# Moving a decoder's second LayerNorm into the self-attention loop, some pairs behind

**Trace summary.** One profiled execution on the slowest core, in us unless ns is written; L12 is line 12 of the kernel. 1 busy time (PEld: TensorE's weight loads), 2 busy tenths in 40 slices (PEclk: granted clock), 3 DMA queues, 4 the chain that ended last, 5 costly groups with the idle time before them and its releaser, 6 DMA issues. The chain is left out here.

```text
span 1585.1 us, 83126 instructions
## 1 busy us (share of the span) xinstructions
PE 1332.6 (84%) x34523; PEld 1212.1 (76%) x34523; DVE 1126.3 (71%) x4638; ACT 761.3 (48%) x2223; POOL 430.9 (27%) x1193
## 2 busy tenths in 40 slices
PE   1627777777756999999999999999999999929997
PEld 1416666666635899999999999999999999829996
DVE  4878888888884676777776677677667677636664
ACT  1427777777732444444444444444444444415553
POOL 0000000000001133333333333333333333324444
PEclk9769999999967999999999999999999999959999
DMA  7000000000034000000000000000000000022332
GB/s 252 1 1 3 3 4 2 3 3 3 3 107 142 9 19 17 19 19 18 19 19 20 16 19 18 20 20 19 18 18 17 20 19 20 11 84 77 95 94 60
DMA packets 42253, 52.60 MB, mean 33 GB/s; under 512 B 5754, under 2 KB 33788, under 8 KB 41752
## 3 DMA queue, kind: packets, MB, share of 16 engines
q1 hardware_dynamic: 35232, 32.77, 7.2%
q0 software_dynamic: 5344, 12.66, 2.3%
q10 hardware_dynamic: 1304, 1.86, 0.3%
HBM read 28.31 MB, written 19.42 MB: 30 GB/s over the span
## 5 line engine op out<-in xcount | busy, mean ns | idle before, releaser
L447 POOL TENSOR_TENSOR X<-X,yv 128x128 f32<-128x128 f32 x64 | 29.4, 459 | 411.4 <-DVE yv L657 411.4
L1049 PE MATMUL sc_ab<-h_a,KH 128*128 128x48 f16 (+2 forms) x4096 | 123.2, 183 | 2.2 <-DVE h_a L1386 2.2
L1049 PE MATMUL sc_ab<-h_b,KH 128*128 128x48 f16 (+2 forms) x4096 | 123.3, 182 | 0.5 <-issue 0.5
L1099 PEld LDWEIGHTS mx_ab<-pmv_b,VH 128*128 128x128 f16 x4096 | 107.1, 96 | 16.2 <-DVE pmv_b L1429 16.2
L976 PE MATMUL z_a<-h_a,WL 128*128 128x64 f16 x2304 | 112.1, 193 | 7.4 <-DVE h_a L1378 1.9
L1099 PE MATMUL mx_ab<-pmv_b,VH 128*128 128x16 f16 x4096 | 113.0, 169 | 5.2 <-DVE pmv_b L1429 0.4
L976 PE MATMUL z_b<-h_b,WL 128*128 128x64 f16 x2304 | 112.0, 193 | 5.7 <-DVE h_b L1378 0.4
L1122 ACT ACTIVATE gt_a<-z_a,sc 128x256 f32<-128x256 f32 x128 | 60.8, 475 | 115.4 <-PE z_a L976 115.4
L1049 PEld LDWEIGHTS sc_ab<-h_a,KH 128*128 128x128 f16 x4096 | 113.2, 96 | 2.3 <-DVE h_a L1386 2.3
L1049 PEld LDWEIGHTS sc_ab<-h_b,KH 128*128 128x128 f16 x4096 | 113.3, 96 | 0.8 <-issue 0.7
L1099 PE MATMUL mx_ab<-pmv_a,VH 128*128 128x16 f16 x4096 | 112.3, 169 | 0.4 <-DVE pmv_a L1429 0.2
(11 more groups left out here) (294 smaller groups left out, 3734.6 us busy)
## 6 DMA issues: line engine op xcount, KB each, us to landing
xr<-sorted_x SPq DMA_DIRECT2D x71, 129.0 KB, 2.1
XT<-in_ctxT SPq DMA_DIRECT2D x1, 4096.0 KB, 13.4
x_scratch<-X SPq DMA_DIRECT2D x1, 4096.0 KB, 16.0
x1r<-x_scratch SPq DMA_DIRECT2D x64, 64.0 KB, 1.8
X<-in_w SPq DMA_DIRECT2D x1, 2048.0 KB, 9.1
sorted_x<-zt SPq DMA_DIRECT2D x12, 129.0 KB, 3.3
out<-ys,xr POOLq DMA_INDIRECT x71
sorted_x<-TOK,slot POOLq DMA_INDIRECT x64, 2.9
```

What stands on the lines that cost most here:

```text
L447: nc.gpsimd.tensor_tensor(xrow, xrow, yv[:, 1 - u, :, :].rearrange("p (g a) d -> p a g d", g=4), ALU.add).then_inc(g_x1, 1)
L1049: mm = nc.tensor.matmul(A.S[:, WIDE * n:WIDE * n + streamed(n)], KH[:, k, pair * P:(pair + 1) * P], A.h[1][:, 2 * n:2 * n + streamed(n) // ...
L1099: mm = nc.tensor.matmul(A.M[:, WIDE * n:WIDE * (n + 1)], VH[:, k, pair, :], A.pm[:, 2 * n:2 * n + WIDE // 2, :].rearrange("p b k -> p (b k)"),
```

**Old kernel.**

- time, median of 3 runs: 1586.23 us (1584.63 to 1587.09)
- the profiled execution's own time: 1586.78 us
- its span in the profile: 1585.1 us
- TensorE (PE) busy: 1332.6 us, 84% of the span
- VectorE (DVE) busy: 1126.3 us, 71%
- ScalarE (ACT) busy: 761.3 us, 48%
- GpSimd (POOL) busy: 430.9 us, 27%
- 300 to 400 us (attention): TensorE, VectorE, ScalarE, GpSimd busy: 73.11, 87.20, 73.41, 9.18 us
- 460 to 470 us (second LayerNorm): the same: 7.00, 10.00, 3.84, 0.00 us
- granted TensorE clock in these two stretches: 0.95, 0.50 of full speed

**Task.**

```python
# x: [128, 64, 128] float32, ctx_1024: [128, 64, 128]
x = x + self_attention(layernorm(x), Wq, Wk, Wv)      # 16 heads of 8, one K and V head of 8 for all
x = x + recurrence(layernorm(x), ctx_1024, ...)       # two LSTM layers with cross-attention, 64 time steps
x = x + experts(layernorm(x), ...)                    # 8 experts, top 1

def layernorm(x, eps=1e-05):
    m = mean(x, -1); v = var(x, -1)
    return (x - m) / sqrt(v + eps)
```

**Patch.** The third block goes. Its work is done in the steps of the attention loop, which gets six more: in step i VectorE aggregates the statistics of pair i-2, GpSimd takes the root of four pairs in every fourth step (as a power of -0.5 with one Newton step) and normalises pair i-6, TensorE transposes that pair into the second bank of psT after its other work, and VectorE writes the two halves of XT of pair i-7. TensorE waits for the second half before it writes that bank again. SyncE stores X in eight parts of eight pairs.

```diff
@@ -393,6 +393,13 @@
             pv = sb("pv", [P, 2 * P])
             rden = sb("rden", [P, NH])
             yv = sb("yv", [P, 2, NH, DK])
+            x1n = sb("x1n", [P, 2, D])
+            x1_mv = sb("x1_mv", [P, NPAIR, 2])
+            x1_rs = sb("x1_rs", [P, NPAIR])
+            ve4 = sb("ve4", [P, 4])
+            yr4 = sb("yr4", [P, 4])
+            yu4 = sb("yu4", [P, 4])
+            mh4 = sb("mh4", [P, 4])
             psSc = ps("psSc", [P, 4, 512])
             psQ = ps("psQ", [P, 512])
             psK = ps("psK", [P, 512])
@@ -427,25 +434,72 @@
             v_y = sem("v_y")
             g_x1 = sem("g_x1b")
             v_x1st = sem("v_x1st")
+            v_ag2 = sem("v_ag2")
+            g_mh = sem("g_mh")
+            g_r2 = sem("g_r2")
+            g_rs2 = sem("g_rs2")
+            g_x1n = sem("g_x1n")
...
 
             with nc.Block() as block:
+                @block.sync
+                def _(sync):
+                    x1w = x1_dram.rearrange("(n two) t d -> (two t) n d", two=2)
+                    for n in range(0, NPAIR, 8):
+                        sync.wait_ge(g_x1, n + 8)
+                        sync.dma_start(x1w[:, n:n + 8, :], Xp[:, n:n + 8, :]).then_inc(s_x1, 16)
+                    sync.wait_ge(s_x1, 16 * NPAIR // 8)
+
                 @block.gpsimd
                 def _(pool):
+                    pool.memset(mh4[:, :], -0.5).then_inc(g_mh, 1)
+                    pool.wait_ge(g_mh, 1)
+
+                    def x1_rstd(q):
+
+                        k = 6 * q
+                        pool.wait_ge(v_ag2, 4 * q + 4)
+                        pool.tensor_scalar(ve4[:, :], x1_mv[:, 4 * q:4 * q + 4, 1], EPS, None, ALU.add).then_inc(g_r2, 1)
+                        pool.wait_ge(g_r2, k + 1)
+                        pool.tensor_tensor(yr4[:, :], ve4[:, :], mh4[:, :], ALU.pow).then_inc(g_r2, 1)
+                        pool.wait_ge(g_r2, k + 2)
+                        pool.tensor_scalar(ve4[:, :], ve4[:, :], -0.5, None, ALU.mult).then_inc(g_r2, 1)
+                        pool.wait_ge(g_r2, k + 3)
+                        pool.tensor_tensor(yu4[:, :], yr4[:, :], yr4[:, :], ALU.mult).then_inc(g_r2, 1)
+                        pool.wait_ge(g_r2, k + 4)
+                        pool.tensor_tensor(yu4[:, :], yu4[:, :], ve4[:, :], ALU.mult).then_inc(g_r2, 1)
+                        pool.wait_ge(g_r2, k + 5)
+                        pool.tensor_scalar(yu4[:, :], yu4[:, :], 1.5, None, ALU.add).then_inc(g_r2, 1)
+                        pool.wait_ge(g_r2, k + 6)
+                        pool.tensor_tensor(x1_rs[:, 4 * q:4 * q + 4], yr4[:, :], yu4[:, :], ALU.mult).then_inc(g_rs2, 1)
+
                     def step(i, u):
+                        if has(i - 6):
+                            n = i - 6
+                            pool.wait_ge(g_rs2, n // 4 + 1)
+                            wait(pool, p_x1t, n - 1)
+                            pool.tensor_scalar(x1n[:, n % 2, :], Xp[:, n, :], x1_mv[:, n, 0:1], x1_rs[:, n:n + 1],
+                                               ALU.subtract, ALU.mult).then_inc(g_x1n, 1)
                         if has(i - 1):
                             n = i - 1
                             pool.wait_ge(v_y, n + 1)
                             xrow = X[:, bass.ds(n * D, D)].rearrange("p (a g d) -> p a g d", a=QA, g=4)
                             nc.gpsimd.tensor_tensor(xrow, xrow, yv[:, 1 - u, :, :].rearrange("p (g a) d -> p a g d", g=4),
                                                     ALU.add).then_inc(g_x1, 1)
+                        if has(i - 2) and i % 4 == 1:
+                            x1_rstd((i - 2) // 4)
+
                     run_steps(pool, step)
 
                 @block.tensor
@@ -494,6 +548,8 @@
                         if has(i):
                             pe.wait_ge(a_ex, i + 1)
                             for hp in range(8):
+                                if hp == 4 and has(i - 7):
+                                    pe.wait_ge(v_x1l, i - 6)
                                 mm = nc.tensor.transpose(psT[:, hp // 4, (hp % 4) * P:(hp % 4 + 1) * P],
                                                          pr[:, u, 2 * hp:2 * hp + 2, :].rearrange("p h k -> p (h k)"),
                                                          ident[:, :])
@@ -528,6 +584,11 @@
                                                               prT[:, 4 * half + j, 64 * b:64 * b + 64],
                                                               start=True, stop=True)
                             mm.then_inc(p_o, 1)
+                        if has(i - 6):
+                            n = i - 6
+                            pe.wait_ge(g_x1n, n + 1)
+                            wait(pe, v_x1l, n)
+                            nc.tensor.transpose(psT[:, 1, 0:P], x1n[:, n % 2, :], ident[:, :]).then_inc(p_x1t, 1)
                     run_steps(pe, step)
 
                 @block.scalar
@@ -633,11 +694,22 @@
                             wait(dve, p_xt, n - 1)
                             nc.vector.tensor_scalar(xn[:, 1 - u, :], X[:, bass.ds(n * D, D)], mvf[:, bass.ds(n * 2, 1)],
                                                     rs[:, bass.ds(n, 1)], ALU.subtract, ALU.mult).then_inc(v_xn, 1)
+                        if has(i - 7):
+                            n = i - 7
+                            dve.wait_ge(p_x1t, n + 1)
+                            nc.vector.tensor_scalar(XT[:, 0, 2 * n:2 * n + 2, :], psT[:, 1, 0:P].rearrange("p (b t) -> p b t", t=T),
+                                                    S, None, ALU.mult).then_inc(v_x1h, 1)
                         if has(i + 2):
                             n = i + 2
                             dve.wait_ge(a_xh, n + 1)
                             nc.vector.scalar_tensor_tensor(xh[:, u, 1, :], psK[:, 0:P], S, xh[:, u, 0, :],
                                                            ALU.mult, ALU.subtract).then_inc(v_xl, 1)
+                        if has(i - 7):
+                            n = i - 7
+                            dve.wait_ge(v_x1h, n + 1)
+                            nc.vector.scalar_tensor_tensor(XT[:, 1, 2 * n:2 * n + 2, :],
+                                                           psT[:, 1, 0:P].rearrange("p (b t) -> p b t", t=T), S,
+                                                           XT[:, 0, 2 * n:2 * n + 2, :], ALU.mult, ALU.subtract).then_inc(v_x1l, 1)
                         if has(i + 1):
                             n = i + 1
                             dve.wait_ge(p_s, n + 1)
@@ -664,6 +736,10 @@
                             nc.vector.tensor_tensor(pr[:, 1 - u, :, :].rearrange("p (g a) k -> p g a k", g=4), sv,
                                                     mxv.unsqueeze(3).broadcast_to([P, 4, QA, 64]),
                                                     ALU.subtract).then_inc(v_sub, 1)
+                        if has(i - 2):
+                            n = i - 2
+                            dve.wait_ge(v_x1st, n + 1)
+                            nc.vector.bn_aggr(x1_mv[:, n, :], x1_st[:, n, :]).then_inc(v_ag2, 1)
                         if has(i + 2):
                             n = i + 2
                             dve.wait_ge(a_hq, 2 * n + 1)
@@ -682,86 +758,8 @@
                                 pmv[:, :].unsqueeze(1).unsqueeze(3).broadcast_to([P, 2, 2, DK]),
                                 ALU.mult).then_inc(v_vb, 1)
                     run_steps(dve, step)
-                    dve.wait_ge(g_x1, NPAIR)
-                    nc.vector.bn_stats(x1_st[:, NPAIR - 1, :], Xp[:, NPAIR - 1, :]).then_inc(v_x1st, 1)
 
...
-            with nc.Block() as block:
-                @block.sync
-                def _(sync):
...
-
-                @block.vector
-                def _(dve):
-                    for n in range(NPAIR):
-                        nc.vector.bn_aggr(mv[:, n, :], x1_st[:, n, :]).then_inc(v_st, 1)
-                    dve.wait_ge(v_st, NPAIR)
-                    nc.vector.tensor_scalar(sd[:, :], mv[:, :, 1], EPS, None, ALU.add).then_inc(v_st3z, 1)
-                    dve.wait_ge(a_sd, 1)
-                    nc.vector.reciprocal(rs[:, :], sd[:, :]).then_inc(v_rs, 1)
-                    dve.wait_ge(v_rs, 1)
-                    for c in range(NC4 + 1):
-                        if c < NC4:
-                            if c >= 2:
-                                dve.wait_ge(p_xt, c - 1)
-                            for n in range(4 * c, 4 * c + 4):
-                                nc.vector.tensor_scalar(xn[:, n % 8, :], Xp[:, n, :], mv[:, n, 0:1], rs[:, n:n + 1],
-                                                        ALU.subtract, ALU.mult).then_inc(v_xn, 1)
-                        if c >= 1:
-                            k = c - 1
-                            dve.wait_ge(a_xt, k + 1)
-                            nc.vector.scalar_tensor_tensor(
```

(14 more changed lines are left out.)

**Effect.** Faster: a run takes 1.6% less time than it did.

The kernel after the change takes 1560.50 us (median of 4 runs, 1559.77 to 1560.76) against 1586.03 us before (median of 4 runs); the ratio is 0.9839, 95% interval 0.9822 to 0.9856. The profiled execution took 1559.77 us with a span of 1558.1 us, 27.0 us less than the span before (the medians differ by 25.5).

| stretch | before | after | difference |
|---|---|---|---|
| start to the first maximum of the loop | 113.35 | 112.85 | -0.5 |
| first to last of the 64 maxima | 323.35 | 323.67 | +0.3 |
| last maximum to the end of the last XT instruction | 42.23 | 18.19 | -24.0 |
| from there to the end (recurrence and experts) | 1106.2 | 1103.4 | -2.8 |

The account below looks back on a forecast made before the run. VectorE was taken to work through most of a pair's 5.1 us in the attention loop; 1586.2 us, less 26.5 for the removed stage, plus 10 for the loop, gave 1570 us, range 1561 to 1581.

Parts of the forecast that it names:

- The loop's term: Attention loop: two VectorE instructions and one bn_aggr more per pair cost 0.20 us, 64 times, 13 us at most, taken as 10.
- the block's: Stage between attention and recurrence: removing its 33.4 us on VectorE, with some 7 us staying, gives back about 26.5 us.
- The tail: Behind the attention loop: bn_aggr, GpSimd's root and four turns stay, 2 us in front and 1.2 a turn, some 7 us.
- The two XT instructions go into VectorE's waits: Attention loop: two instructions of 0.29 us each fill idle times of 0.35 and 0.25 us; some 0.05 remains.
- The forecast's other way: Attention loop: idle times are no room, a pair costs the full 0.73 us, about 1606 us in all; chance of slower 0.05.
- the bn_aggr costs its full 0.15: Attention loop, ahead of QS, where VectorE doesn't wait: the added bn_aggr costs its 0.15 us per pair.
- GpSimd has room: Attention loop: GpSimd can take one more instruction per pair, having one of 459 ns per pair before.
- the transpose falls into TensorE's wait: Attention loop: TensorE's extra transpose falls into its own wait for VectorE's VB; no size given.

**Why the prediction was wrong by some 10 us, and where.**

The forecast was 1570 us, range 1561 to 1581; measured were 1560.50 us. The direction and the main mechanism held. The main cause of the gain is the removed block: from the end of the loop's last bn_stats to the end of the last XT instruction VectorE needed 33.4 us before and 9.4 after. These are 24.0 of the 27.0 us by which the two profiled executions differ; the medians differ by 25.5. It could be a gain of this size because the same work in the loop cost next to nothing: from the first to the last of the 64 maxima it is 323.4 us before and 323.7 after. The loop's term was 9.7 us too high and the block's 2.5 us too favourable, so the two errors partly cancel in the sum.

A turn below is the time from the start of one pair's maximum on VectorE to that of the next pair's. An even turn is one of the many alike, at TensorE's full clock; a long turn is one over 5.5 us.

- **The block gives back 26.5 us: 24.0 measured.** The tail was put at 7 us and took 9.4. What stands ahead of its turns was put at 2 us and took 3.6 (445.35 to 448.99), of which GpSimd's chain for the root of the last four pairs is 2.9 and the power alone 1.04. The four turns were put at 1.2 us each; three took 1.25, the first 2.0, as GpSimd's normalisation of 0.79 us stands ahead of it and beside the others.
- **The two XT instructions go into VectorE's waits: right, with some luck in the sizes.** 0.05 us of them was to remain, and nothing did. The room was read too large: from the end of VB to the maximum it was taken as 1.34 us with idle times of 0.35 and 0.25, in a turn of 5.08 us ahead of a long one, while an even turn has 1.18 us with 0.34 and 0.10. The instructions were priced too high as well, at 0.29 us each, while such an instruction without a wait puts the next start off by 0.20 us only (313.05 to 313.25). With the two left out of the loop an even turn stayed at 4.99 us. Placed a few instructions earlier, behind KS, where VectorE has no wait, they made it 5.50 us and the kernel 1625.13 us, slower than before the change. The forecast's other way, in which the idle times are no room at all and the time is 1606 us, didn't come.
- **The loop grows by 10 us, 0.20 us a pair, of which the bn_aggr costs its full 0.15: the step that failed.** Measured were +0.3 us. A full duration was put where the turn pays only the distance from one start to the next (0.09 us), less what the instruction behind it is shorter (0.02). Alone in the kernel before, it made the even turn 4.98 in place of 4.92 us; left out of the change, the turn fell from 4.99 back to 4.92. Over the 63 turns 0.07 us are 4.4 us.
- **These 4 us were not seen either, which no term of the sum foresaw.** Some turns take about 1.1 us more: TensorE has 1.2 GHz for some 3 us of them, and VectorE waits about 1 us for ScalarE. There were 11 before and 8 after. Above 63 even turns the loop took 13.4 us before and 9.3 after, 4.1 less, and together with the 4.4 that is its +0.3 us. The number of long turns differs between the variants: it is 3 in the change with the aggregation left out, 10 with the two XT instructions left out, 12 with the transposes left out, and 9 in the kernel before with the aggregation added alone; where VectorE's extra 0.5 us lay on the path, 38 turns were over 6.0 us. So within the change the bn_aggr went with more than its 4.4 us: without it the whole kernel took 1550.87 us, 9.6 less, while added alone to the kernel before it made 0.7 us (1587.29 against 1586.55). Each count comes from one execution, and what sets it was not settled. More work on TensorE didn't by itself lower it: one transpose more per step in the kernel before left 11 long turns and the time at a ratio of 1.000 (0.999 to 1.001).
- **GpSimd has room, and the transpose falls into TensorE's wait: right.** TensorE's idle time that VectorE's VB ends went from 1.40 to 1.17 us in an even turn. VectorE's normalisation takes 330 ns before and after, so GpSimd's traffic didn't stretch it.
- The remaining 2.8 us of the two profiles lie in the recurrence and the experts, whose code is the same: from the end of the last XT instruction to the end it is 1106.2 us before and 1103.4 after. It is also 1104.5 us in the kernel before with one transpose more per step, 1105.2 with one bn_aggr more, and 1106.0 in the kernel after without its transposes. I take this for scatter; 0.5 us more lie ahead of the loop.

**What to carry to other kernels.**

Work of a later stage can be taken into a loop for next to nothing if each instruction goes to a place where its engine waits, and if those waits are long enough; the engine's busy share (87% here) doesn't tell, the idle time before single instructions does. The same two instructions a few lines away cost 0.51 us a turn, 29 us in all, and with the clock another 34. Price an instruction in a dense stretch by the distance from its start to the next one's, not by its duration, and in a loop whose TensorE idles at times, count the turns at the lower clock before and after: they can be worth as much as what the change costs. Before an idle time is taken for room, look whether the turn is an even one.

**What the runs showed of the hardware.**

- **A fill on GpSimd held a copy on VectorE.** In the run whose XT was filled with zeros on GpSimd ahead of the loop (128 x 16384 float16), with its XT instructions left out, the two engines' timeline reads

```profile
85.23 13.75 POOL L467 MEMSET XT<- 128x16384 f16 x1
85.24 14.03 DVE L637 COPY wrep<-wq_sb 128x512 f32<-128x512 f32 x1 [0.87 <-PEq L66]
```

The same copy takes 0.43 us in the kernel after the change. It started 0.01 us behind the memset and ended 0.29 us behind it, so it was held for all its length. It started 0.44 us later than in the kernel after the change (84.80) and took 13.60 longer: these are the 14.0 us by which the loop began later. The Trainium skill, "SBUF — State Buffer", section "Who interferes with whom", says that a VectorE copy in a mode that uses both ports and a GpSimd instruction exclude each other, and that whoever issues first keeps the shared pair for the whole instruction. The trace agrees in order and length, 13.75 us of memset and 14.03 us of copy; the copy's mode doesn't stand in it.

- **GpSimd's normalisation is slower than its addition.** With one input tensor and two numbers per partition it takes 795 ns for 128x128 float32, the addition of two tensors 458 ns, and VectorE's normalisation of the same shape 330 ns. In the tail three normalisations take 2.36 us in a row, so the spacing bears the duration out. The Trainium skill, "GPSIMD Engine Reference", section "Engine selection", has it the other way round: GpSimd about two times slower than VectorE for two-input operations, and roughly at line rate with one input. Here the measurement decides.

- **The lower clock takes a share of its own.** With the two XT instructions behind KS, 0.51 us more per turn on VectorE's path, TensorE's idle time that VB ends was 1.73 us in a turn of 5.50 us, in place of 1.17 after the change, and its mean granted clock from 240 to 320 us was 0.82 of 2.4 GHz in place of 0.98. A turn with the lower level takes 6.58 us in place of 5.50: from 311.7 us on, the granted clock is 0.50, 0.50 and 0.64 in its first three microseconds, and 1.00 in the next three. The idle time alone doesn't tell how often this comes: in the kernel before with one transpose more per step it was 1.14 us in place of 1.40, and 11 turns were long in both.
